# Attention loop of a one-core transformer layer: Q ring, first-pass pairs, denominators in four strips, three partial sums

## The diff under test

The Q tiles in transposed form become one ring of four (QTs), and T2 goes away: the negated maximum is written to a small tile, stored to DRAM, and loaded back as a row into the transposed Q tile (`send_max`). Pass one issues one pair of matmuls (both heads, one half of the keys) after each score matmul. GpSimd makes three partial sums with five additions; the third lies in an unused part of KT_raw. DEN puts out four strips of 32 partitions and 256 columns (head and query half). VectorE inverts those, eight small copies bring the reciprocals into quarters (`send_rden`), and `spread` transposes them over the bank as before. TAIL, the count of feed-forward tiles that carry the loop's first work, goes from 16 to 14.

```diff
-TAIL = 16
+TAIL = 14
...
+        acc_c = KT_raw[:, 1, :, :].rearrange("p u (h q) -> p u h q", h=2)
         QT_raw, QTs = sb_both("QT", [P, 4, QH])
-        QT1 = QTs[:, 0:2, :]
-        QT2 = QTs[:, 2:4, :]
...
-        SLOT = {"K0": 0, "K1": 0, "T1": 1, "DEN": 3, "T2": 5}
+        SLOT = {"K0": 1, "K1": 1, "T1": 2, "DEN": 3}
...
+            def send_max(it, lu):
+                v = lu + 2
+                sp.wait_ge(t_negm, at(it, v, 1, 1))
+                sp.dma_start(md[v % 2].rearrange("c p -> p c"), negm[:, v % 2, :, :].rearrange("p e t -> p (e t)"),
+                             allow_slow_non_contiguous=True).then_inc(t_ms[v % 2], 16)
+                sp.wait_ge(t_ms[v % 2], 16 * (v // 2 + 1) if it is None else it * 64 + 16 * (v // 2 + 1))
+                for e in range(2):
+                    row = e * ST + MCOL
+                    sp.dma_start(QTs[row:row + 1, v % 4, :].bitcast(F32),
+                                 md[v % 2, e * QT:(e + 1) * QT, :].rearrange("(o t) p -> o (t p)", o=1)).then_inc(t_mx[v % 2], 16)
+
+            def send_rden(it, lu):
+                sp.wait_ge(t_rd, at(it, lu, 1, 1))
+                sp.wait_ge(t_rb, at(it, lu, 1, 1))
+                for e in range(2):
+                    for half in range(2):
+                        for r in range(2):
+                            src, dst = 32 * (2 * e + half), 32 * (2 * e + r)
+                            sp.dma_start(rden_t[dst:dst + 32, 8 * half:8 * half + 8], rden_own[src:src + 32, :]).then_inc(t_rx, 16)
...
                     if lu % 4 == 2:
                         sp.wait_ge(t_misc, misc_index(it, lu - 1, "K1") + 1)
                         load_k(it, lu // 4 + 2)
+                    send_rden(it, lu)
+                    send_max(it, lu)
                     sp.wait_ge(t_nrm, at(it, lu, 1, 3))
                     sp.dma_start(cd[ds(at(it, lu, 1) * P, P), :], ctx_nrm[:, lu % 2, :]).then_inc(t_cst[lu % 2], 16)
...
-                    for a, (first, kt) in enumerate([(0, 1), (2, 3), (None, 4), (None, 5), (None, 6), (None, 7)]):
+                    for a, (first, kt) in enumerate([(0, 1), (2, 3), (4, 5), (None, 6), (None, 7)]):
...
-            def reduce(it, lu, qt, e):
+            def reduce(it, lu, kt):
-                dve.wait_ge(t_p1, at(it, lu + 2, 16, 4 * qt + 3 + e))
+                dve.wait_ge(t_p1, at(it, lu + 2, 16, 2 * kt + 2))
...
-                V.transpose(den_t, ps_misc).then_inc(t_dt, 1)
+                V.transpose(den_t[:, 0:QH // 2], ps_misc[:, 0:QH // 2]).then_inc(t_dt, 1)
                 dve.wait_ge(t_dt, at(it, lu, 1, 1))
-                V.reciprocal(rden_t[:, :], den_t[:, ::32]).then_inc(t_rd, 1)
-                dve.wait_ge(t_rd, at(it, lu, 1, 1))
+                V.reciprocal(rden_own[:, :], den_t[:, 0:QH // 2:32]).then_inc(t_rd, 1)
+
+            def spread(it, lu):
+                dve.wait_ge(t_rx, at(it, lu, 128, 128))
                 V.transpose(ps_misc.rearrange("p (b j) -> p b j", j=32),
                             rden_t[:, :].unsqueeze(2).to_broadcast([P, QH // 32, 32])).then_inc(t_rb, 1)
...
-                    for qt in range(2):
-                        reduce(it, lu, qt, 0)
-                        reduce(it, lu, qt, 1)
-                    invert(it, lu)
+                    for kt in range(8):
+                        reduce(it, lu, kt)
+                        if kt == 4:
+                            invert(it, lu)
+                        if kt == 6:
+                            spread(it, lu)
+                    negmax(it, lu)
                     normalise(it, lu)
-                    for qt in range(2, 4):
-                        reduce(it, lu, qt, 0)
-                        reduce(it, lu, qt, 1)
-                    negmax(it, lu)
...
-                    for a in range(2):
+                    u2 = (lu - 1) % 2
+                    for a, part in enumerate([acc[:, u2, 0, :, :], acc[:, u2, 1, :, :], acc_c[:, u2, :, :]]):
                         for e in range(2):
-                            last = mm(ps_misc[e * DV:(e + 1) * DV, :], ones[:, 0:DV], acc[:, (lu - 1) % 2, a, e, :],
-                                      start=a == 0, stop=a == 1)
+                            for half in range(2):
+                                row = 32 * (2 * e + half)
+                                last = mm(ps_misc[row:row + 32, 0:QH // 2], ones[:, 0:32],
+                                          part[:, e, half * (QH // 2):(half + 1) * (QH // 2)],
+                                          start=a == 0, stop=a == 2)
...
+            def fill_pair(it, lu, kt):
+                if kt == 0:
+                    pe.wait_ge(t_miscev, before_unit(it, lu))
+                g2 = (lu + 2) // 4 % 2
+                qt, kc = kt // 2, kt % 2
+                pe.wait_ge(t_red, at(it, lu + 2, 16, 2 * kt - 2))
+                for e in range(2):
+                    mm(ps_f[kc][:, e * 512:(e + 1) * 512], QTs[e * ST:(e + 1) * ST, (lu + 2) % 4, qt * P:(qt + 1) * P],
+                       KT[e * ST:(e + 1) * ST, g2, kc * 512:(kc + 1) * 512], start=True, stop=True).then_inc(t_p1, 1)
...
             def scores(it, lu, kt):
                 pe.wait_ge(t_e, at(it, lu, 8, kt + 2))
                 if kt == 0:
-                    pe.wait_ge(t_miscev, before_unit(it, lu))
+                    pe.wait_ge(t_mx[lu % 2], it * 128 + 32 * (lu // 2 + 1))
...
                         scores(it, lu, kt)
+                        fill_pair(it, lu, kt)
                         if kt == 0:
                             weighted(it, lu - 1, 7, False, True)
...
-                        if kt % 2 == 0:
-                            fill_all(it, lu, kt // 2)
```

More of the change, by code:

```diff
@@ L74, in build @@
         vd = nc.dram_tensor("vd", ((GROUPS // 2 + 1) * L, 2 * DV), F32, kind="Internal").ap()
+        md = nc.dram_tensor("md", (2, 2 * QT, P), F32, kind="Internal").ap()
         cd = nc.dram_tensor("cd", ((UNITS + 1) * P, QH), F32, kind="Internal").ap()
@@ L153, in build @@
         mpart = sb("mpart", [P, 2, QT * 2 * 2])
+        negm = sb("negm", [P, 2, 2, QT])
         den_t = xT[:, :, :].rearrange("p r c -> p (r c)")
+        rden_own = sb("rden_own", [P, QH // 64])
         rden_t = sb("rden_t", [P, QH // 32])
@@ L213, in build @@
         t_p1, t_red, t_negm = sem("t_pass1_in_psum"), sem("t_pass1_reduced"), sem("t_negmax_ready")
+        t_ms = [sem(f"t_negmax_stored{i}") for i in range(2)]
+        t_mx = [sem(f"t_negmax_in_row{i}") for i in range(2)]
         t_s, t_e, t_pv = sem("t_scores_in_psum"), sem("t_exp_done"), sem("t_pv_done")
@@ L216, in build @@
         t_dt, t_rd, t_rb, t_nrm = sem("t_den_transposed"), sem("t_den_inverted"), sem("t_rden_spread"), sem("t_ctx_normalised")
+        t_rx = sem("t_rden_in_quarters")
         t_cst = [sem(f"t_ctx_stored{i}") for i in range(2)]
@@ L227, in build @@
         o_st = [sem(f"o_stored{i}") for i in range(2)]
-        PRO = [(-3, "T1"), (-3, "K0"), (-3, "K1"), (-2, "T1"), (-1, "T1"), (-1, "T2")]
-        SLOT = {"K0": 0, "K1": 0, "T1": 1, "DEN": 3, "T2": 5}
+        PRO = [(-3, "T1"), (-3, "K0"), (-3, "K1"), (-2, "T1"), (-1, "T1")]
+        SLOT = {"K0": 1, "K1": 1, "T1": 2, "DEN": 3}
         BODY = []
@@ L236, in build @@
             k = {0: ["K0"], 1: ["K1"]}.get(lu % 4, [])
-            BODY += [(lu, n) for n in sorted(["T1", "T2", "DEN"] + k, key=lambda n: SLOT[n])]
+            BODY += [(lu, n) for n in sorted(["T1", "DEN"] + k, key=lambda n: SLOT[n])]
         def misc_index(it, lu, name):
@@ L250, in before_unit @@
                 return it * len(BODY) + len(PRO)
-            return misc_index(it, lu - 1, "T2") + 1
+            return misc_index(it, lu - 1, "T1") + 1
         def misc_of(lu, slot):
@@ L379, in _ @@
             load_k(0, 1)
+            def send_max(it, lu):
[16 more added lines that the diff above has]
+                            sp.dma_start(rden_t[dst:dst + 32, 8 * half:8 * half + 8], rden_own[src:src + 32, :]).then_inc(t_rx, 16)
+            send_max(None, -2)
             for n in (NF - 4, NF - 3, NF - 2, NF - 1):
@@ L383, in _ @@
                 sp.wait_ge(f_ys[h], YS_ALL[h])
+            send_max(None, -1)
             sp.dma_start(wo, w_out.rearrange("(c p) d -> p c d", p=P)).then_inc(o_w, 16)
@@ L401, in _ @@
                 sp.dma_start(y_pick_rows[:, ds(it * (8 * D), 8 * D)], y_stage).then_inc(o_pick, 16)
+            for h in range(2):
+                sp.wait_ge(t_mx[h], 32 * (UNITS // 2 + 1))
             xo = x.rearrange("b (t p) d -> (b t) p d", p=P)
@@ L430, in _ @@
                     load_rows(t - 2)
+                if t == LATE + 1:
+                    send_rden(None, UNITS)
         @block.gpsimd
@@ L512, in _ @@
             nc.gpsimd.memset(acc[:, 1, :, :, :], 1.0).then_inc(t_set, 1)
-            pool.sem_inc(t_add, 6)
+            nc.gpsimd.memset(acc_c[:, 1, :, :], 1.0).then_inc(t_set, 1)
+            pool.sem_inc(t_add, 5)
             for h in range(2):
@@ L523, in _ @@
```

(70 more changed lines are left out.)

## The program it belongs to

```python
# D_K = 16, D_V = 64, 16 heads, 4 key/value heads, L = 1024
qkv = xn @ W_attn                       # q and k get rotary embedding
qg = q.reshape(B, N_KV, GROUP, L, D_K)
scores = jnp.einsum('bkgqd,bkld->bkgql', qg, k) / D_K ** 0.5
probs = jax.nn.softmax(scores, axis=-1)
ctx = jnp.einsum('bkgql,bkle->bkgqe', probs, v)
out = ctx.transpose(...).reshape(B, L, N_HEADS * D_V) @ W_out + b_out
```

## Baseline

| | before |
|---|---|
| median of 3 runs | 1060.66 us (1059.94 to 1063.91) |
| profiled execution's own time / its span | 1059.72 us / 1057.8 us |
| TensorE busy | 952.7 us, 90% of the span |
| VectorE busy | 700.5 us, 66% |
| GpSimd busy | 672.0 us, 64% |
| ScalarE busy | 454.9 us, 43% |
| DMA | 105.82 MB, 140912 packets |
| span of the loop, by its context copies (L709) | 32 copies, first at 426.7 us, last at 958.5 us |

### Its profile

How to read it: one execution, slowest core, us unless ns; L and a number is a source line. 1 busy time by engine, 2 the same in 40 slices (tenths; PEclk the granted TensorE clock), 3 DMA queues, 4 the chain that set the end, 5 groups by cost and what they waited for, 6 DMA issues and landing times.

```text
span 1057.8 us, 17367 instructions
## 1 busy us (share of the span) xinstructions
PE 952.7 (90%) x4894; PEld 526.4 (50%) x4895; DVE 700.5 (66%) x986; ACT 454.9 (43%) x650; POOL 672.0 (64%) x372
## 2 busy tenths in 40 slices
PE   4775697999989999999999999999999999998776
PEld 3554586778877777333333333333333333332666
DVE  5848764455536665576766676766767676777887
ACT  2541122222223222556555565656565555655221
POOL 2539168134530001688988898989889898988643
PEclk9988899899989999999999999999999999999888
DMA  6898435133351112321203110222112221114665
GB/s 213 227 270 287 150 130 184 55 109 109 121 155 43 40 41 55 90 71 36 70 27 100 45 60 30 64 87 58 49 35 69 76 64 30 60 46 118 184 189 155
DMA packets 140912, 105.82 MB, mean 100 GB/s; under 512 B 36672, under 2 KB 130880, under 8 KB 140352
## 3 DMA queue, kind: packets, MB, share of 16 engines
q1 hardware_dynamic: 124768, 75.52, 24.6%
q10 hardware_dynamic: 11360, 15.08, 4.2%
q0 software_dynamic: 4736, 14.68, 4.2%
HBM read 57.28 MB, written 41.94 MB: 94 GB/s over the span
## 4 chain that ended last, share of the span: by engine, by line
PE 66%; DVE 10%; issue 7%; DMA 7%; POOL 4%; ACT 3%; SPq 2%; ACTq 0%; POOLq 0%; DVEq 0%
PE ps L1256 21%; PE ps_s L1248 8%; PE ps_f L1239 8%; PE ps L1133 7%; PE ps_f L1112 6%; PE ps L1213 5%; POOL xd L486 3%; ACT big L704 3%; PE ps_s L1112 3%; DMA wrk<-yd 2%; PE ps L1208 2%; PE ps L1203 2%; DMA xt_in<-xd 2%; DMA kd<-wrk 2%; PE ps_f L1119 2%
## 5 line engine op out<-in xcount | busy, mean ns | idle before, releaser
L947 DVE TENSOR_REDUCE mpart<-ps_f 128x2 f32<-128x1024 f32 x256 | 301.8, 1219 | 143.0 <-PE ps_f L1239 121.6
L704 ACT ACTIVATE big<-ps_s 128x1024 f32<-128x1024 f32 x256 | 262.2, 1024 | 188.5 <-PE ps_s L1248 188.3
L529 POOL TENSOR_TENSOR big<-big 128x1024 f32<-128x1024 f32 x128 | 299.1, 2376 | 0.6
L1256 PE MATMUL ps<-big,mid 128*64 128x512 f32 x1032 | 278.3, 618 | 0.8 <-DVE wrk L813 0.6
L539 POOL TENSOR_TENSOR big<-big 128x1024 f32<-128x1024 f32 x64 | 151.2, 2363 | 64.0 <-ACT big L704 64.0
L1248 PE MATMUL ps_s<-QT_r,KT_r 64*128 64x512 f32 x512 | 117.2, 449 | 8.1 <-ACT big L704 8.1
L1239 PE MATMUL ps_f<-KT_r,QT_r 64*128 64x512 f32 x512 | 95.8, 445 | 2.9 <-DVE mpart L947 2.9
L1239 PEld LDWEIGHTS ps_f<-KT_r,QT_r 64*128 64x128 f32 x512 | 39.1, 184 | 107.7 <-DVE mpart L947 69.5
L1256 PEld LDWEIGHTS ps<-big,mid 128*64 128x64 f32 x1032 | 51.0, 134 | 77.6 <-issue 75.8
L1248 PEld LDWEIGHTS ps_s<-QT_r,KT_r 64*128 64x128 f32 x512 | 49.0, 184 | 80.3 <-issue 75.5
L1112 PE MATMUL ps_f<-big_r,xT_hi 128*128 x232 | 76.8, 412 | 0.0
(11 more groups left out here) (161 smaller groups left out, 1426.8 us busy)
## 6 DMA issues: line engine op xcount, KB each, us to landing
mid<-qd SPq DMA_DIRECT2D x36, 256.0 KB, 2.9
cd<-big SPq DMA_DIRECT2D x33, 256.0 KB, 2.1
qd<-wrk SPq DMA_DIRECT2D x16, 512.0 KB, 3.3
big<-cd SPq DMA_DIRECT2D x16, 512.0 KB, 5.7
yd<-wrk SPq DMA_DIRECT2D x55, 128.0 KB, 1.7
mid<-kd SPq DMA_DIRECT2D x20, 256.0 KB, 4.0
xt_in<-xd SPq DMA_DIRECT2D x39, 128.0 KB, 2.1
big<-L_ffn_expert_gate_up ACTq DMA_DIRECT2D x4, 1024.0 KB, 8.6
```

What stands on the lines that cost most here:

```text
L529: nc.gpsimd.tensor_tensor(o, o, probs[:, kt, :, :], ALU.add).then_inc(t_add, 1)
L704: nc.scalar.activation(probs[:, kt, :, :], ps_s[:, :].rearrange("p (h q) -> p h q", h=2), ACT.Exp, scale=SCALE).then_inc(t_e, 1)
L947: V.tensor_reduce(mpart[:, lu % 2, 4 * qt + 2 * e:4 * qt + 2 * e + 2], ps_f[e][:, :].rearrange("p (c k) -> p c k", c=2), AX.X, ALU.max).th ...
L1256: last = mm(ps_ctx[e * DV:(e + 1) * DV, :], v_nat[:, g2, kt, :], probs[:, kt, e, :], start=start, stop=stop)
```

## Timing with the edit

The edit cost 19.0% of the run time.

The changed kernel took 1263.38 us (median of 4 runs, 1258.06 to 1266.5) against 1061.22 us before: a ratio of 1.190, 95% interval 1.185 to 1.195. It is slower by about 202 us, where 31 us of gain had been forecast.

A forecast was written before the change was run, and what follows sets the result against it. The prediction took TensorE to set the attention loop's pace, at 17.2 us a unit. Savings of 0.66 + 0.3 + about 0, 1.0 us a unit, made 32 us over 32 units: 1030 us, range 1008 to 1056.

The forecast's parts named there:

- TensorE's savings: Attention loop, TensorE's work: 0.66 us, 0.3 us and about 0 saved, 1.0 us a unit, 32 us over 32 units.
- the second transpose: TensorE, attention loop: dropping the second transpose of each Q tile saves 0.66 us a unit.
- the denominators: TensorE's denominator sums: 1.89 us each become 1.4 to 2.5 us in four strips, counted as about 0 saved.
- the even spread: First-pass matmuls, one pair per key tile: fewer TensorE waits on VectorE and the exponentials, estimated 0.3 us a unit.
- The copies: Eight reciprocal copies per unit, between inversion and spreading: some 4 to 6 us, about 3 us filled by VectorE's reductions.
- The maxima: Each maximum goes out and back as a row by small transfers: about 8 us, with a whole unit to land in.
- Prologue and tail unchanged: Outside the attention loop, before and after it: the prediction claimed no change in time.
- The strongest way to the other side: Loop: copies queue behind large loads, TensorE waits 2 us a unit, about 1090 us; slower by over 0.5% given 0.13.

## Looking back

### Why the prediction was wrong

The main cause of the 202 us is the eight small copies that bring the reciprocals into place. VectorE waits for them between the inversion of the denominators and a reduction that TensorE and the next maximum need. With the copies alone taken out, the changed kernel took 1095.5 us instead of 1263.4. The second cause is the store of the maxima, which the issuing engine awaits in line: with store and row loads alone taken out it took 1170.0 us. With both transports out, the copies as well as the store and row loads of the maxima, it took 1047.2 us.

- *TensorE's savings* (0.66 us for the second transpose, about nothing for the denominators, 0.3 us for the even spread; 1.0 us a unit): right in sum, and in part by luck. With both transports out, the 28 ordinary periods of the loop took 448.3 us against 475.2 before, 0.96 us a unit less. The denominators, counted at about nothing, saved 0.29 us: in the chain they took 1.43 us against 1.72. With the 0.66 us that makes 0.95 us, so as far as these figures go nothing is left for the even spread. The 1.43 us is the low end of the forecast's 1.4 to 2.5, which the forecast tied to four strips that overlap. The loop as a whole saved 21.0 us, since its three turns from one round of eight units to the next took 5.9 us more, and the end gave back 8.1 us, whose cause no run shows; so even this kernel stood at 1047.2 us and not at the forecast 1030.

The denominators in the chain of the kernel before and of the kernel after (start us, us, what):

```profile
621.33 1.72 PE ps L1213 x8
```

```profile
702.24 1.43 PE ps L1254 x24
```

- *The copies* ("some 4 to 6 us", of which VectorE "fills about 3 us" with reductions): this is the step that failed. The sum set the uncovered part to nothing, though the two figures left 1 to 3 us a unit, on the engine whose next instruction TensorE waits for. Measured in two units of the kernel after: eight issues take 4.96 us, the last lands 1.7 to 3.1 us later, and from the inversion to that landing it is 6.9 to 7.5 us. VectorE waited 3.7 us a unit with the store and row loads of the maxima out, 5.2 us with them in. Moving the spreading behind the last reduction, with nothing else changed, gave back 100 us (1163.2 against 1263.4).
- *The maxima* ("about 8 us" out and back, "with a whole unit to land in"): too small, since the store alone took 10.3 us. The two prices behind it, 3.8 us for a load of many packets and 2.1 us for a simple store, add up to 5.9 and not to 8, and neither is a store of single elements. But the slack was the wrong measure in the first place. The data had time, but the engine that issues all the loop's transfers stops until the store has landed, 9.6 us a unit, so the copies, loads and stores behind it start late. From one such store to the next the chain ran 20.4 us where a unit had taken 17.2, and it set the pace in 11 of the 18 units from 500 to 900 us. To move the wait behind the copies did not help: 1291.0 us, with Q loads of 12.1 us issued behind the store.
- *Prologue and tail unchanged*: wrong for the tail, which cost 42 of the 202 us. Behind the last context copy the kernel after takes 141.5 us, before 99.3 us, and 107.4 us with both transports out. The output's loads stand on the same issuing engine, behind the last store of maxima and again behind the last eight copies.

The kernel after at the end of the loop, from its timeline (start us, us, what; then idle before and releaser):

```profile
1140.75 0.39 SPq L390 DMA_DIRECT2D md<-negm  x1
1151.68 0.55 SPq L395 DMA_DIRECT2D QT_r<-md  x2
1152.43 0.39 SPq L429 DMA_DIRECT2D cd<-big  x1
1153.20 0.59 SPq L433 DMA_DIRECT2D big<-big  x1
...
1159.06 2.29 DVE L1068 TENSOR_TENSOR big_r<-wrk,big_r 128x2048 fp32r<-128x2048 f32 x1 [16.17 <-DMA big<-big]
```

For 10.9 us nothing is issued, though the row that is awaited belongs to a unit that does not exist; VectorE's wait of 16.2 us follows from it.

- *The strongest way to the other side* (copies queue behind loads, VectorE stalls, the shared bank frees late, 2 us a unit lost, 1090 us): right about the issuing engine and VectorE's wait, wrong in what the copies queue behind and in size. They stood behind the awaited store (9.6 us a unit), not behind the loads (a Q load takes 0.42 us to issue), and with that store out, when every copy was issued in time, VectorE still waited 3.7 us a unit. The unit grew by 5.1 us (22.3 against 17.2) in place of a net 1 us. A late last reduction also makes the next maximum late, which delays the issuing engine in turn, and TensorE's clock falls when it waits. What the clock costs by itself was not separated; as an estimate, TensorE's busy time was 18.0 us a unit (321.8 us over 143 exponentials, eight to a unit) against 16.1 us with both transports out (388.3 us over 193), so up to 1.9 us a unit.

The fall of the clock in the kernel after, in its timeline around one wait (same columns):

```profile
713.78 0.73 DVE L1010 STREAM_TRANSPOSE ps<-rden_t 128x512 f32<-128x512 f32 x1 [4.72 <-DMA rden_t<-rden_own]
...
714.42 1.19 DVE L984 TENSOR_REDUCE mpart<-ps_f 128x2 f32<-128x1024 f32 x1
...
715.66 0.54 PE L1280 MATMUL ps_f<-KT_r,QT_r 64*128 64x512 f32 x2 [3.10 <-DVE mpart L984]
...
716.13 1.97 PE L1297 MATMUL ps<-big,mid 128*64 128x512 f32 x4
```

The same trace from 716 to 718 and from 718 to 726 us; the last three columns are the granted clock, the DMA share and GB/s:

```profile
716.00:718.00 2.00, 2.00 (x6) 0.29 (x4) 1.70 (x3) 0.00 (x0) 0.26 (x1) 0.50 0.23 2
718.00:726.00 8.00, 8.00 (x58) 3.44 (x56) 4.15 (x5) 3.94 (x5) 2.67 (x2) 0.91 0.00 0
```

The four instructions of a product with V take 1.08 us elsewhere and 1.97 us here, at a granted clock of 0.50, the lower of the two levels (1.2 and not 2.4 GHz), after 3.1 us without a matmul. From 500 to 900 us the granted clock is 0.88, and 0.99 in the kernel without both transports. The Trainium skill, "TensorE: Matmul & The Clock Gate", section "HAM oscillation — how this bites in real kernels", describes a loop that waits for transfers in each pass and resumes each time at the lower clock; this trace agrees, with 1.97 us against 1.08 us.

### What to carry to other kernels

A transfer that replaces work on the busiest engine must be priced on two further paths: the order of the engine that consumes it, and the in-order queue of the engine that issues it. Slack for the data is not slack for the engine that awaits it in line. If the price of a round trip and its cover are both in the estimate, their difference belongs in the sum; and a wait should stand behind everything in its engine's order that others need (here one moved call was worth 100 us).

### What the runs showed of the hardware that was not expected

- The store of the maxima moves 4 KB as 1024 elements of 4 bytes and landed after 10.3 us in the median (8.9 to 11.7), while a load of 256 KB in 1024 rows of 256 bytes landed in 3.8 us in the kernel before. So the count of pieces, 1024 in both, does not set the time alone. Nor were the DMA engines busy for that long: in the unit shown above the store was issued at 715.8 us and its landing awaited until 726.1 us, and the DMA share is 0.23 from 716 to 718 us and 0.00 from 718 to 726. What the last eight microseconds wait for is not shown. The Trainium skill, "DMA: Bandwidth & Descriptors", section "Rules for kernel authors", says that a strided last dimension becomes one descriptor per element and should be rearranged; the trace agrees, with 1040 packets from 715.8 to 726.1 us, when this store was in flight.
- Transfers issued right behind that store landed late too: Q loads took 12.1 us with the wait for the store moved behind the copies, against 3.9 us where the issuing engine held them back until the store was done.
- Each of the eight copies of 1 KB took the issuing engine about 0.6 us, 4.96 us in all, while one landed 1.8 us after its issue with the store and row loads of the maxima left out. So the issuing, not the landing, is the larger part of their price.
- Twenty-four matmuls that write four strips of 32 partitions by 256 columns took 1.43 us, eight that write two strips of 64 by 512 columns took 1.72 us: a ratio of 0.83, where the columns streamed shrink to 0.75 if all strips overlap in both.
- With the wait for the store of the maxima moved behind the copies, ScalarE and VectorE stood up to 6.4 us at a time with a releaser that the profile only calls "remote" (50.9 us over 11 times for ScalarE, 47.3 us over 12 for VectorE, from 500 to 900 us). What held them stays open.
